# Seven T blocks in one piece, then a whole G, in the third to the seventh quad

**Profile.** The page is one execution under the profiler, slowest core; times in us unless marked ns, Lnnn a source line. Parts: engine busy times, 40 slices in busy tenths (PEclk is TensorE's granted clock), DMA queues, the critical chain, the costliest instruction groups (busy, mean ns, idle before and its releaser), DMA issues.

```text
span 85.9 us, 3194 instructions; the slowest of 8 cores (81.6 to 85.9 us)
## 1 busy us (share of the span) xinstructions
PE 77.1 (90%) x1243; PEld 63.6 (74%) x1243; DVE 57.0 (66%) x91; ACT 37.6 (44%) x107; POOL 26.8 (31%) x30
## 2 busy tenths in 40 slices
PE   1995966996998999999999799999999999999961
PEld 1441546772897686889998599889999999989950
DVE  3735858936999969499977877898988606200030
ACT  4200802402787733566642488258465338030140
POOL 3187750674580383700746301820000000000000
PEclk9999999999999999999999999999999999999999
DMA  0960110011000000069620175116545000000000
GB/s 3 271 172 22 26 28 0 8 28 28 4 22 14 4 21 15 14 164 265 217 51 1 28 210 154 44 20 210 183 128 149 0 0 0 4 8 0 8 0 4
DMA packets 3042, 5.42 MB, mean 63 GB/s; under 512 B 934, under 2 KB 1472, under 8 KB 3028
## 3 DMA queue, kind: packets, MB, share of 16 engines
q1 hardware_dynamic: 2180, 4.13, 16.5%
q0 software_dynamic: 704, 0.64, 3.7%
q10 hardware_dynamic: 144, 0.46, 1.8%
HBM read 5.22 MB, written 0.00 MB: 61 GB/s over the span
## 4 chain that ended last, share of the span: by engine, by line
PE 68%; DVE 10%; issue 8%; DMA 5%; another core or an unknown queue 3%; POOL 2%; ACT 1%; DVEq 0%; ACTq 0%; POOLq 0%
PE banks L366 31%; PE banks L389 22%; DVE products L654 7%; PE banks L472 6%; PE banks L414 5%; DMA rows<-table,row_sb 3%; DMA ids_sb<-ids 2%; PE banks L334 2%; PE banks L456 2%; POOL rows L305 1%; PE banks L486 1%; DVE products L702 1%; DVE cyclic L697 1%; DVE products L704 1%
## 5 line engine op out<-in xcount | busy, mean ns | idle before, releaser
L366 PE MATMUL banks<-diagonal,products 128*64 128x80 f32 (+1 forms) x832 | 33.7, 236 | 2.6 <-issue 1.3
L366 PEld LDWEIGHTS banks<-diagonal,products 128*64 128x64 f32 (+1 forms) x832 | 29.6, 134 | 7.7 <-issue 6.8
L305 POOL DMA_INDIRECT rows<-table,row_sb x22 | 25.8, 1173 | 27.2 <-PE banks L366 16.8
L670 DVE TENSOR_TENSOR t_low<-banks,t_high 128x320 fp32r<-128x320 f32 x36 | 16.6, 487 | 9.2 <-ACT t_high L537 7.2
L537 ACT ACTIVATE t_high<-banks 128x320 fp32r<-128x320 f32 x36 | 15.3, 437 | 14.0 <-PE banks L366 12.4
L664 DVE TENSOR_TENSOR products<-cyclic 128x1638 f32<-128x1638 f32 x10 | 18.6, 1856 | 0.0
L389 PE MATMUL banks<-t_high,w_high 128*128 128x320 f32 (+1 forms) x42 | 13.8, 329 | 0.1
L389 PE MATMUL banks<-t_high,w_low 128*128 128x320 f32 (+1 forms) x42 | 12.9, 307 | 0.0
L389 PE MATMUL banks<-t_low,w_high 128*128 128x320 f32 x36 | 11.1, 307 | 0.0
L654 DVE TENSOR_TENSOR products<-cyclic 128x819 f32<-128x819 f32 x11 | 10.4, 1011 | 0.2
L414 PE MATMUL banks<-t_first,w_sum 128*128 128x320 f32 (+1 forms) x28 | 8.5, 442 | 0.7 <-issue 0.7
(11 more groups left out here) (55 smaller groups left out, 44.7 us busy)
## 6 DMA issues: line engine op xcount, KB each, us to landing
w_sb<-w SPq DMA_DIRECT2D x4, 448.0 KB
top_sb<-top SPq DMA_DIRECT2D x4, 256.0 KB, 2.8
w_part<-pairs_b ACTq DMA_DIRECT2D x1, 448.0 KB
w_part<-pairs_a SPq DMA_DIRECT2D x1, 448.0 KB
w_sb<-w SPq DMA_DIRECT2D x1, 384.0 KB
rows<-table,row_sb POOLq DMA_INDIRECT x22
w_sb<-w SPq DMA_DIRECT2D x1, 320.0 KB
top_dense<-top SPq DMA_DIRECT2D x1, 32.0 KB, 2.7
```

Source lines behind the costliest of these rows:

```text
L305: pool.indirect_dma_start(rows[0:n, m, DIM * q:DIM * (q + 1)], None, table, bass.IndirectOffsetOnAxis(ap=row_sb[0:n, 2 * m + q:2 * m + q + ...
L366: last = nc.tensor.matmul(t_bank[row:row + count, col:col + STEP_COLS], products[:, step % RING, pair:pair + count], diagonal[:, step, :], ...
L670: nc.vector.tensor_tensor(t_low[u % 2][:, c, :], t_bank_of(u, c)[:, 0:COLS], t_high[u % 2][:, c, :], ALU.subtract).then_inc(low_kept, 1)
```

**Timings so far.**

| what | value |
|---|---|
| time, median of 3 runs | 87.6 us (87.15 to 88.51) |
| time of the profiled execution | 87.49 us |
| its span, slowest core (5) | 85.9 us (cores 81.6 to 85.9) |
| granted TensorE clock | 1.000 on seven cores, 0.995 on core 7 (1 is 2.4 GHz) |
| busy: PE, DVE, ACT, POOL | 77.1, 57.0, 37.6, 26.8 us |
| T matmuls (L366), all | 33.7 us busy, 2.6 us idle before them |
| T runs of the fourth to the eighth quad start at | 34.61, 42.15, 50.52, 57.79, 65.07 us |
| first landing of gathered rows in the chain of waits | 2.43 us |
| third T block of the sixth quad ends, turn behind it | 52.34 us |
| last product of VectorE before the T run of 65.07 | 63.00 us, 1.85 us long |

**Reference program.**

```python
e = jnp.stack([tbl_f[ids[:, f]] for f in range(39)], axis=1)
h0 = jnp.einsum('bid,bjd,ijh->bhd', e, e, W0)
h1 = jnp.einsum('bid,bjd,ijh->bhd', e, h0, W1)
z = jnp.concatenate([h0, h1], axis=1).sum(axis=-1)
h = jnp.concatenate([z, dense_ctx], axis=1)
h = jnp.maximum(h @ W_top1 + b_top1, 0.0)
h = jnp.maximum(h @ W_top2 + b_top2, 0.0)
y = h @ W_top3
```

**Modification.** In the loop over the quads of index 2 to 6, the G matmuls leave the loop over the two groups of blocks (0 to 2 and 3 to 6) and follow it. Turns that stood between a half of T and a half of G now stand inside the T run, or between it and G. Two gathers and five loads are released by other counts of T blocks. The eighth quad keeps its order.

```diff
-GATHER_AFTER_T = {6: 17, 7: 21, 8: 28, 9: 31, 10: 38}
-LOAD_AFTER = (22, 24, 25, 34, 36, 41, 43, 44, 46, 48)
+GATHER_AFTER_T = {6: 17, 7: 21, 8: 27, 9: 32, 10: 38}
+LOAD_AFTER = (22, 23, 24, 34, 35, 41, 42, 43, 46, 48)
@@
                         take_t(u, (c,), range(QUAD))
                     if (u, start) in TURNS:
                         turn(TURNS[u, start])
-                    for c in range(start, end):
-                        take_first_g(u - 1, c) if u - 1 < PLAIN else take_g(u - 1, c)
+                for c in range(CHUNKS):
+                    take_first_g(u - 1, c) if u - 1 < PLAIN else take_g(u - 1, c)
```

**Predicted.** The prediction took TensorE to bound the stretch: 0.76 us saved on passages less 0.36 us given back, net about 0.4 us, plus 0.2 us from the fifth quad, giving 87.0 us, range 85.9 to 88.2.

**Effect.** New time over old: 1.029, so slower.

The changed kernel took 89.84 us, the median of 4 runs (89.6 to 91.41), against 87.38 us of the kernel before (4 runs, 86.89 to 88.51). The ratio is 1.029, 95% interval 1.021 to 1.037: slower by 2.9%.

A forecast was written before the change was run, and what follows sets the result against it.

The forecast's parts named there:

- TensorE bounds the stretch, and VectorE is off the path: From the third quad on, TensorE runs matmul behind matmul, about 7.27 us a quad; VectorE has about 7.0 us of work.
- Removed passages between T and G give 0.76 us, the transposes inside T runs take 0.36 back, net 0.4: Four quads save 0.19 us each on T-to-G-and-back passages; turns now inside T runs return 3 x 0.12 us.
- Banks and products bring no new wait: Sixth T block starts at 3.0 us, its bank free by 1.9; second products gain up to 0.4 us of slack.
- Waits should not grow: Across the reordered quads, the change was to add no waits; bank and second pair of products were the cases argued.
- The loads closer together: Within the slower case, closer loads plus a late gather 9 bring one more stall like the fifth quad's 1.1 us.
- The rival, 88.7 us by a late gather for the sixth quad: Gather 9 starts one block later, needing 6.35 of 6.5 us; with another stall 88.7 us. Over 2% slower: chance 0.05.
- 0.2 us back from the fifth quad's slow stretch: Fifth quad: 54 matmuls take 2.50 us before 0.44 us idle; part may come back, counted as 0.2 us.

**Why the prediction was wrong.**

The prediction was 87.0 us with a range to 88.2; measured were 89.84 us, 2.9% slower. Each quad has two sets of matmuls, T and G, and transposes of gathered rows between or inside them. The main cause: one transpose on TensorE, behind the fourth quad's T run, had to wait for gathered rows on six of eight cores, up to 3.27 us, where nothing waited before. With that transpose alone moved behind the following G, the kernel took 87.66 us, 1.003 of before instead of 1.029.

- *TensorE bounds the stretch, and VectorE is off the path.* Right for the matmuls and for VectorE. But TensorE was followed only against ScalarE and VectorE, and the chain of GpSimd issue, DMA transfer and transpose was checked in one place only.
- *Removed passages between T and G give 0.76 us, the transposes inside T runs take 0.36 back, net 0.4.* Right in size where nothing waited, though the sum names four such transposes and takes three; four at the same 0.12 us leave 0.28. The one core that never waited in these quads needed 29.70 us for four of them, against 30.16 us on the best core before, 0.46 us less. The two terms were not measured apart. A transpose inside a T run costs 0.25 us as assumed (33.41 to 33.66 on that core).
- *Banks and products bring no new wait.* Right, no such wait appeared. The second pair of products did come earlier, which the prediction booked as slack. It was a cost elsewhere: on six cores the earlier product held a GpSimd gather issue for 2.66 to 2.70 us instead of 1.00, and the next issues moved back with it. Those six are the cores on which the transpose waited, here and in the two kernels with the new order and the old gather counts. On the other two cores the issue got through, and the transpose did not wait. No run takes this hold away alone.
- *"Waits should not grow."* This is the step that failed. Late rows were considered for the transpose in the sixth quad, since its gather count had been changed, with 6.35 us needed of 6.5. The one in the fourth quad kept its count and was passed over. But half a G went from in front of it: from the third quad's transpose to this one passed 11.79 to 11.99 us before, and 10.45 us in the changed kernel where it did not wait. Its last gather issue had started 0.5 to 0.9 us ahead of the first 448 KB load; now, on the six cores, it started between 0.14 us ahead of that load and 0.25 us behind it, and 3.7 to 6.1 us passed until its rows were there. With the first three loads delayed until those rows had landed, the issue was still held on the six cores, but the wait was zero on every core and the time 87.99 us.
- *The loads closer together.* The prediction priced this as one more stall of 1.1 us within the rival. With the new order and all old counts the kernel took 88.00 us (1.006) and waited at most 1.81 us there; with the closer loads added it waited 3.37 us on the same core, and the ratio was 1.011. So the order made the wait and the closer loads lengthened it. In time their share is not shown, as the two intervals overlap (1.002 to 1.009, 1.004 to 1.018), and how the rest up to 1.029 divides between loads and gather counts stays open.
- *The rival, 88.7 us by a late gather for the sixth quad.* The kind of loss was right and the place was the minor one: that wait exists (0.24 to 1.60 us on seven cores).
- *0.2 us back from the fifth quad's slow stretch.* Not seen as a saving. With all gathers earlier and no wait for rows left, the kernel still took 88.82 us (1.009); on the slowest core a T run took 4.9 instead of 3.8 us, with no wait for any engine or transfer and a granted clock of 1.00. Its cause stays open, and so why the 0.5 us gained on three cores of it never reached the slowest one.

The Trainium skill, page "DMA: Bandwidth & Descriptors", section "Issuing engines are not separate DMA queues", says that DMAs started from different engines run on the same 16 DMA engines and interleave. By that rule a gather issued beside 1.3 MB of loads lands late; the trace agrees, with 5.63 us on the slowest core, where the DMA engines were busy for 0.87 of the time from 38 to 42 us, against 2.43 us for the first rows of the kernel before, where that share fell from 0.58 to 0.14.

**What to carry to other kernels.**

When a change takes work from in front of an instruction, list every transfer that this work was covering, also those whose own trigger is unchanged, and compare for each the time from trigger to use before and after. Releases written as counts of finished blocks are moments only in one order of the blocks: after a reordering each must be worked out anew. The changed lists in the old order made one transpose wait 1.17 to 2.29 us on all eight cores. Where an instruction of one engine starts within hundredths of a microsecond of one that can hold it, count on the longer time; here two cores of eight were spared it. A core that never waited, in the same execution, hints at what the reordering itself is worth; here 0.5 us on that core, hidden elsewhere under waits of up to 3.3 us, and with those waits removed it still did not show in the time.

**What the runs showed of the hardware.**

- A gather issue on GpSimd that starts 0.04 us or more behind the start of a float32 product of two SBUF operands on VectorE (128 x 1638), and before its end, ends 0.82 to 0.89 us behind the product in all 331 such pairs of the eight traces: at 34.60 us against 33.72 on one core. Alone it takes about 1.00 us, held up to 2.70. Within 0.03 us of each other it goes either way: in 79 pairs the issue took at most 1.00 us and the product 1.88 to 1.93, in 14 the issue was held and the product took 1.85 or 1.86. An issue that started 0.72 us ahead of the product was not held, and the product took its usual 1.85 us.
- Gathered rows of 30 KB per issue needed 2.43 us from their last issue under light traffic and up to 6.12 us among three 448 KB loads. Last issues that started between 0.14 us ahead of the first load and 0.25 us behind it met waits of 0.36 to 3.27 us; starts 1.02 and 1.03 us ahead of it met none.
- After 3.27 us without a matmul on one core the granted clock was still 1.00 until 41 us, 1.2 us after TensorE had started again, then 0.50 from 42 to 44 us, and 1.00 again from 45 us. The G in it took 1.5 us more, so the wait of 3.27 us cost nearly 5. In the same execution a wait of 1.68 us was followed by 0.50 from 40 to 42 us, and one of 2.23 us by no fall.
